# Loading and normalising x per batch, with two adjacency tiles ahead of it

## The diff under test

x is loaded in two halves, one for each batch, with a semaphore each. The first normalisation runs once for each batch, on 8 blocks of 64 channels instead of 16, and whoever uses H0A waits for its own batch's. In ORDER the load queue now issues two tiles, batch 0's half of x, four tiles, batch 1's half, and then the remaining tiles (before: x, then the tiles). VectorE compares tiles 0 and 1 and removes the diagonal ahead of batch 0's first part; batch 1's first part stands between the compares of tiles 5 and 6, its second between those of tiles 6 and 7, and its third behind that of tile 9. The rest of ORDER is the same.

```diff
 ORDER = (
-    "nAAWDAnAnDXDDDADUADDUUUMDDAAWDDADUDTRBDMMBUATDUUUUMWADAADgBBMBB...
+    "AAWnDAADDDnDADUnADDUXnUUMDDAnAWDDADUDTRBDMMBUATXDUUUUMWnADAADgBBMBB...
...
-    add("X", "lx")
-    for part in range(3):
-        add("n", "n0", part)
+    for b in range(B):
+        add("X", "lx", b)
+        for part in range(3):
+            add("n", "n0", b, part)
...
             if layer == 0:
-                return XC[:, :, :], H0A[:, :, 0:C], slice(0, B * T)
+                own = slice(T * b, T * b + T)
+                return XC[:, own, :], H0A[:, own, 0:C], own
...
                 if kind == "lx":
-                    e.dma_start(X[:, :, :, :], x_d).then_inc(d_x, 16)
+                    b, = a
+                    e.dma_start(X[:, b], x_d[:, b]).then_inc(d_x[b], 16)
...
# messages (TensorE) and result (VectorE)
-                w.wait_ge(v_h0, 1)
+                w.wait_ge(v_h0, b + 1)
...
# ScalarE's share of the normalisation
-                if (kind, *a) != ("n0", 0):
+                if (kind, *a) != ("n0", 0, 0):
                     w.wait_ge(d_const, CONST)
                 if kind == "n0":
-                    deviation(0, 0, *a)
+                    deviation(0, *a)
...
-            def first_norm(part):
+            def first_norm(b, part):
                 if part == 0:
-                    w.wait_ge(d_x, 16)
-                norm(0, 0, part, X[:, :, :, :].rearrange("p b t c -> p (b t) c"), H0A[:, :, 0:C], v_h0)
+                    w.wait_ge(d_x[b], 16)
+                norm(0, b, part, X[:, b], H0A[:, T * b:T * b + T, 0:C], v_h0)
```

More of the change, by code:

```diff
@@ L49 @@
 ORDER = (
[L50 to L54, removed]
+    "AAWnDAADDDnDADUnADDUXnUUMDDAnAWDDADUDTRBDMMBUATXDUUUUMWnADAADgBBMBBMMBMBRksNUsMsNsMNUUUSsDSSUsDssMUs"
+    "sDsSSsDLLDsSsDsSDDASDsAAWTDRDDBMDDBhDTDMDFDdFlMFBMdRMmmBBgdVBdBmdFemdBHetNmFFdKKFsmNdFNdKsmdsmemdvKe"
+    "KkdKtemtLmmSveKhtslSvsStSsossStssKLsfsLJtQssKssQJpLQtpSJQttptLZZQJtKZQtdtZStdLtdZmtpdmmtQYttdtYtetJt"
+    "dSdVmHemtZKOEtZKtdZmmKdtYEYmveKQmtOKQQmOdKtvKdeYevQqmdpomKKOetpKQtQJOQtJttJtEQQtQtpQttQJtftttEEtGOOJ"
+    "qQttOEtOOYpQttqOtQqOttQtOtjYtpQtqtEOqjqEqpqqiqqiYii"
 )
@@ L417, in feat @@
             return v[:, :, at:at + 2 * w].bitcast(F32)
-        d_um, d_eye, d_const, d_late, d_last, d_x, d_out = (
-            sem(n) for n in ("d_um", "d_eye", "d_const", "d_late", "d_last", "d_x", "d_out"))
+        d_um, d_eye, d_const, d_late, d_last, d_out = (
+            sem(n) for n in ("d_um", "d_eye", "d_const", "d_late", "d_last", "d_out"))
+        d_x = [sem(f"d_x{i}") for i in range(B)]
         d_sca = [sem(f"d_sca{t}") for t in range(T)]
```

## The computation

```python
# x (16,1024,64), adj (16,1024,1024) f32, nodemask (16,1024)
h = relu(layernorm(x))                       # over the 64 channels
x = x + (adj / clip(adj.sum(2), 1)) @ h      # layer 0
h = relu(layernorm(x))
neigh = (adj > 0) & ~eye
rank = cumsum(neigh, -1) - neigh             # layer 1: ranks along a row
skip = where(nb > 10, (nb + 1) // 2, 1)      # nb = neigh.sum(-1)
rem = neigh & (skip > 1) & (rank % skip == skip - 1) & mask
adj_d = where(rem | rem.T, 0, adj)
s = sort(where(adj_d > 0, h, inf))           # per node and channel
agg = sum_q w_q * interpolated quantile tau_q of s
x = x + (relu((h + agg) @ W1 + b1) @ W2 + b2) * mask
```

## Where the time went without the edit

| | before |
|---|---|
| median of 3 runs | 222.1 us (222.03 to 226.72) |
| profiled execution, its own time | 220.97 us |
| its span, slowest core (core 2) | 219.1 us |
| spans of all cores | 215.0 to 219.1 us |
| TensorE matmul busy | 170.5 us (78%) |
| VectorE busy | 171.9 us (78%) |
| ScalarE busy | 114.7 us (52%) |
| GpSimd busy | 56.4 us (26%) |

### One profiled run, no edit

How to read it: one execution, slowest core, us unless ns; L and a number is a source line. 1 busy time by engine, 2 the same in 40 slices (tenths; PEclk the granted TensorE clock), 3 DMA queues, 4 the chain that set the end, 5 groups by cost and what they waited for, 6 DMA issues and landing times. The chain is left out here.

```text
span 219.1 us, 5048 instructions; the slowest of 8 cores (215.0 to 219.1 us)
## 1 busy us (share of the span) xinstructions
PE 170.5 (78%) x1981; PEld 136.5 (62%) x1981; DVE 171.9 (78%) x462; ACT 114.7 (52%) x225; POOL 56.4 (26%) x83
## 2 busy tenths in 40 slices
PE   0089999999697989997876769899985847971941
PEld 0047889985486979777443569888654635841631
DVE  1676359867461799999899998999999999936970
ACT  2146868103688966857593457378764342303200
POOL 0001016344440093002078201000604000570063
PEclk9999999999999999999999957999999675555755
DMA  4999982025139410001034487000000000000000
GB/s 123 281 331 327 329 262 74 3 81 225 75 118 303 130 52 3 0 4 62 2 123 187 145 220 242 3 6 0 21 0 3 0 3 1 13 26 6 0 18 24
DMA packets 10111, 20.96 MB, mean 96 GB/s; under 512 B 1891, under 2 KB 4579, under 8 KB 10084
## 3 DMA queue, kind: packets, MB, share of 16 engines
q1 hardware_dynamic: 7716, 14.59, 21.9%
q0 software_dynamic: 1792, 5.90, 6.9%
q10 hardware_dynamic: 576, 0.12, 0.3%
HBM read 14.71 MB, written 5.90 MB: 94 GB/s over the span
## 5 line engine op out<-in xcount | busy, mean ns | idle before, releaser
L824 PE MATMUL psG<-AT,HL 128*64 128x256 f16 (+5 forms) x768 | 39.6, 257 | 2.8 <-ACT WORK L1088 1.5
L824 PEld LDWEIGHTS psG<-AT,HL 128*64 128x64 f16 x768 | 35.4, 110 | 5.1 <-issue 2.8
L707 PE MATMUL psT<-UM,NEIT 128*128 128x512 f16 (+3 forms) x128 | 22.8, 328 | 13.6 <-DVE NEIT L1277 11.9
L694 PE MATMUL psL<-H0A,AT 128*128 128x65 f32 x256 | 30.2, 274 | 0.0
L694 PEld LDWEIGHTS psL<-H0A,AT 128*128 128x128 f32 x256 | 29.7, 192 | 0.3
L1666 POOL DMA_INDIRECT out<-FR x16 | 15.7, 982 | 52.3 <-DVE FR L1447 48.6
L1343 DVE TENSOR_SCALAR AT<-POS 128x1024 f16<-128x1024 f16 (+9 forms) x50 | 25.2, 552 | 3.8 <-ACT POS L1027 2.7
L707 PEld LDWEIGHTS psT<-UM,NEIT 128*128 128x128 f16 x128 | 12.7, 108 | 22.6 <-issue 14.4
L1637 POOL DMA_INDIRECT rows<-VR,IDX x16 | 17.5, 1094 | 17.5 <-DVE VR L1314 12.6
L1314 DVE TENSOR_TENSOR VR<-psG,VR 128x512 f16<-128x512 f32 x24 | 16.2, 686 | 6.3 <-PE psG L747 4.7
L1027 ACT ACTIVATE POS<-psT 128x512 f16<-128x512 f16 x32 | 17.0, 605 | 6.2 <-PE psT L757 6.2
(11 more groups left out here) (153 smaller groups left out, 319.4 us busy)
## 6 DMA issues: line engine op xcount, KB each, us to landing
AT<-in_adjt SPq DMA_DIRECT2D x16, 512.0 KB, 12.2
RR<-rows SPq DMA_DIRECT2D x16, 256.0 KB, 4.2
FR<-rows SPq DMA_DIRECT2D x2, 528.0 KB, 6.4
X<-in_x SPq DMA_DIRECT2D x1, 512.0 KB, 5.6
rows<-VR,IDX POOLq DMA_INDIRECT x16, 3.3
out<-FR POOLq DMA_INDIRECT x16
CH<-in_ch SPq DMA_DIRECT2D x1, 128.0 KB, 13.9
CI<-in_ci SPq DMA_DIRECT2D x1, 96.0 KB
```

What stands on the lines that cost most here:

```text
L694: m = e.matmul(ps["L"][:, 65 * t:65 * t + 65], AT[:, slot(n), kk, t * P:t * P + P], H0A[:, T * b + 2 * kp + kk, :], start=(kp == kk == t = ...
L707: m = e.matmul(o[:, kk * P:COLS], half(t // 4)[:, at:at + P], UM[:, 0:COLS - kk * P], start=(kk == 0), stop=(kk == 3), skip_group_check=True)
L824: m = e.matmul(o[C * g:C * g + C, at:at + cols], HL[:, hl, b, k, :], OHB[:, n % 2, c0:c0 + cols], start=(k == 0 and hl == 0), stop=(k == T ...
```

## Measured

Run time went up by 1.6%.

| | before | changed |
|---|---|---|
| first comparison, median | 222.06 us | 229.55 us of 4 (225.51 to 234.85) |
| its ratio, 95% interval | | 1.0162 [1.0118, 1.0205] |
| profiled execution, own time | 220.97 us | 225.51 us |
| its span, slowest core | 219.1 us | 222.7 us (core 1) |
| own time less that span | 1.87 us | 2.81 us |

The changed kernel is slower, by 1.6% in the first comparison and by 1.0% in the repeat.

A forecast was written before the change was run, and what follows sets the result against it. In the first 30 us, adjacency tile arrival and a TensorE that never rests from 11.9 us set the pace. Early start left (0 to 0.4 us) and added work sum to minus 0.4 to plus 0.5 us: 222.0 us, range 220.6 to 223.4.

The forecast's parts named there:

- The start of TensorE: First rank products: tile 1 lands about 1.6 us sooner, TensorE starts near 10.3 instead of 11.9, gaining at most 1.6 us.
- That little of it survives to 24 us: Up to 23.5 us: batch 1's square precedes the eighth PSUM eviction, three banks hold TensorE, 0 to 0.4 us left.
- That the last part of batch 1's normalisation mostly hides: VectorE, 30 to 45 us: batch 1's last step, about 0.9 us, mostly hides as TensorE is busy 14.88 of 15.
- The cost of the split in VectorE's time: VectorE: splitting the normalisation adds six more operations; no separate size was given.
- The rival: Strongest slower path: blocked evictions cost TensorE about 0.8 us, late 0.9 us shows whole, 223.8 us; no chance of its own.

The follow-up runs named there:

- the repeat: The changed kernel run again unaltered, against the kernel before, on another chip: 225.73 us, median of 7, ratio 1.0100 [1.0052, 1.0149].

## Looking back

### Why the change made the kernel slower, and where the prediction failed

The prediction said 222.0 us, within 220.6 to 223.4: an early start of 1.6 us that is used up by 24 us, and added work that hides. The changed kernel took 1.0162 times the time of before, and 1.0100 times on a second chip (225.73 against 222.84 us): 3.6 and 1.7 us more by the means of the executions compared.

**The main cause.** The early start gave nothing, and two costs came on top of it, one inside the cores and one at the end. TensorE started 1.5 us earlier on the mean of the cores (2.0 in the repeat). By 24 us it stood at +0.8 us (repeat -0.1). Then, between 37 and 39 us, every core lost 0.62 us, because the last part of batch 1's normalisation (a reciprocal and a scaled relu) stands on VectorE in front of the removals (the thinning's work on the ranks) that TensorE's next product needs. And 0.9 and 0.6 us came behind the slowest core's span, where the changed kernel still fetches instructions. Together that is 1.5 of the first 3.6 us and 1.2 of the repeat's 1.7. What is left, 2.1 and 0.4 us, stays open: it lies partly in the first trace's state at 24 us and for the rest in the slowest core past 45 us, where single cores also move between two executions of one kernel.

**The start of TensorE: right.** About 1.6 us were forecast, 1.5 and 2.0 measured. On the slowest core of each trace tile 1 was compared at 9.31 instead of 10.58 us, and TensorE began at 10.6 instead of 11.9.

**That little of it survives to 24 us: right in size for one trace, and the reason is one of several.** The prediction expected 0 to 0.4 us left, because ScalarE's square of batch 1 stands in front of the eighth eviction and the three PSUM banks then hold TensorE. The repeat had 0.1 us left, but the first trace was 0.8 us behind, 0.6 of it by core 7 alone, where a tile and the mask landed late. TensorE did wait for evictions, 1.0 and 0.8 us on the mean of the cores. But with batch 1's normalisation left out altogether these waits fell to 0.3 us, and 2.0 us at the start still became 0.1 us at 24. So the square alone was not it. The loads carry the same bytes up to and with the seventh tile in either order, and TensorE, once early, meets later waits instead: one is for batch 0's half of x, which the change moved behind two tiles. In the changed kernel, core 1, TensorE's waits from 9 to 24 us (total, times, longest) are:

```profile
PE psT L711 <- DVE NEIT L1281: 10.9, 2, 10.6
PE psL L698 <- DVE H0A L1227: 0.9, 1, 0.9
```

The second row was not foreseen: the first message product waits 0.9 us (0.7 and 0.4 on the mean of the cores) for the normalised half, which was ready at 18.1 us. The prediction followed batch 1's half through VectorE and ScalarE step by step, and did not ask when batch 0's, now late, would be wanted. The Trainium skill's page "DMA: Bandwidth & Descriptors", section "Queues, rings and completion order", says that each DMA engine consumes the descriptors of a ring in order. The trace agrees: the halves of x were first used at 10.38 and 18.65 us, behind the two and the six tiles issued ahead of them.

**That the last part of batch 1's normalisation mostly hides: wrong, and this is the failed step that a single move settles.** The prediction put about 0.9 us of VectorE work into 30 to 45 us and let most of it hide since TensorE was busy 14.88 us of 15. That row holds the reason against hiding too: VectorE was at 14.19 of the same 15 us, and it feeds TensorE there. The time from the start of the first class product near 37 us (L719 before, L723 changed) to that of the next message product is 1.77 us on all cores of the kernel before and 2.39 us on all cores of the changed one, in two traces of each. That is 0.62 us, so that 0.3 of the 0.9 us hid. On core 1 of the changed kernel:

```profile
PE psG L743 <- DVE RM L1310: 0.7, 1, 0.7
```

With that part moved ahead of the layer 0 result, into a stretch in which VectorE waits 4.28 us for TensorE, the interval is 1.77 us again, the kernel stands 0.2 us ahead of before at 45 us, and its ratio is 1.0040 [0.9970, 1.0110]. With x split and both halves loaded first, no tile ahead of them, the gap is there on every core, and the ratio is 1.0128 [0.9951, 1.0304].

**The cost of the split in VectorE's time: small, as forecast.** VectorE's busy time rose by 0.7 us. A reduction over half of x took 0.68 us, so two take 1.36 where one over the whole took 1.22. The Trainium skill's page "VectorE: DVE Perf Modes", section "⚠️ The TRN2 errata — SBUF-src ops pay a fixed extra latency per instruction", states that an instruction pays a fixed cost whatever its length. The trace agrees, with 0.14 us for each pass that is halved.

**Time outside the span: not in the prediction at all.** It reckoned only with what the cores do. Own time less the slowest core's span was 1.84 to 1.87 us before, 2.80 and 2.46 us in the changed kernel. That is 0.9 us of the first difference and 0.6 of the second, a term that the prediction put at nothing without a reason. It goes with instruction fetches that begin behind a core's last instruction. The kernel before has none, the changed kernel two on nearly every core, and its execution of 225.51 us ended 0.24 us before the end of core 1's last fetch, at 225.75 us; the other changed trace has the same 0.23 us. Six small fills added to the kernel before, in idle time, brought such fetches to seven of eight cores and raised own time less span to 2.27 us; with two small copies and a second load added as well it was 2.18 us. So added instructions bring 0.3 to 0.4 us whatever they do. Why the changed kernel's fetches end later still is open. The Trainium skill's page "Runtime: NRT & Kernel Launch", section "Instruction fetch mechanics", calls the cost of crossing into a new block of instructions mostly hidden. At this kernel's end it is not: the execution ends with the fetch.

**The rival.** The prediction's way to a slower end, 223.8 us, put the late third part whole and a blocked eviction together. The late part came, with 0.62 of its 0.9 us, and so did waits for evictions, though without batch 1's square other waits take their place. The measured time lies above even this path, since the fetches and the slowest core's late steps are not in it. Blocked evictions are largest where the whole of x comes behind two tiles: there TensorE waited 2.1 us for ScalarE on core 3, and the kernel was 1.6 us behind at its first message product.

**What is open.** The kernel without batch 1's normalisation is 0.1 us ahead at 45 us and still takes 1.0098 [1.0039, 1.0158]. Of its 2.2 us by the means of the executions, 0.5 is outside the span; the mean of the spans is 0.4 us longer, but the slowest core's 1.6 us, on average 221.9 us against 220.2. Its core 1 waits long for a product near 195 us. ScalarE's waits from 170 us on (total, times, longest), core 1, of this kernel:

```profile
ACT CO L1108 <- PE psL L867: 7.1, 1, 7.1
```

In the changed kernel, on the same core of the first comparison:

```profile
ACT CO L1107 <- PE psL L866: 7.0, 1, 7.0
```

In the kernel before, that core's longest wait of this copy was 2.8 us:

```profile
ACT CO L1103 <- PE psS L845: 3.8, 2, 2.8
```

The kernel with six fills has the same 7.0 us on its core 1, with none of the change in it, and core 3 of the kernel before waits 7.0 us for the same product. In every trace two to four cores of the die with the longer spans have such a wait. It therefore isn't the change's own; why a core falls into it was not tried. A lower granted clock is not the reason for the longer spans: as the mean of all cores and executions it was 0.886 and 0.885 in the changed kernel and 0.881 to 0.883 in the kernel before. Between 45 us and the end single cores move by 1.4 to 6.4 us even between two traces of the kernel before, on two chips, while the mean moves by 0.3. The slowest core, which sets the metric, is the place where such steps show most.

### What to carry to other kernels

Work moved to a later place is hidden only where its own engine waits: look at what the engine does next and who needs that, not at how busy the other engine is; two engines near 15 of 15 us in one stretch, one feeding the other, are a chain, and the move costs what exceeds its slack (here 0.62 of 0.9 us). An earlier start is worth only as much as the next arrivals allow, and whatever was pushed back to make room for it is wanted somewhere: follow that operand to its first user. For changes under 1% compare all cores and several executions, and compare own time with span as well, since a few instructions more can cost as much as the step that one is looking at. Count the instruction fetches behind the last instruction on every core, and not on the slowest alone: with six fills the core with the longest span was the only one without any.

### What the runs showed of the hardware that was not expected

- The part of the time outside the slowest core's span is not a constant of the launch. It was 1.84 to 1.87 us on average of 31 executions of the kernel before on three chips, 2.27 us with six one-column fills in idle time, and 2.80 and 2.46 us with the change. Where the core that finishes last fetches instructions behind its last one, the execution's own time is the end of that fetch less 0.23 to 0.24 us, in seven traces of seven.
- The interval around the first product that reads the removals is the same within 0.02 us on all cores and chips (1.77 or 2.39 us, from the first class product to the next message product), while the arrival of a tile can differ by 3.3 us from core to core: tile 2 was compared at 12.32 us on core 1 and at 15.66 us on core 7 of one execution.
- The granted clock was 1.00 in all three stretches up to 45 us in the profiled executions of both kernels, yet TensorE's first rank products took twice the time of later ones of the same shapes (12 in 3.36 us on core 3 of the kernel with two tiles ahead of the whole x, against 24 later ones in 3.44 us on core 3 of the kernel before). This cost 0.9 and 1.1 us in the traces of before, mean of the cores, 1.1 and 1.3 us in the changed kernel's, and 2.6 us with two tiles ahead of the whole x, where TensorE waits between its first products.
